# Local attention of the last feed-forward stage: softmax division on GpSimd ahead of the mix, the mix with features on partitions, no transpose of its output, a new order on all engines

## What was changed

1. The sum of each row of exponentials is made by a VectorE reduction of `prob` (128 x 512) instead of by a column of ones in v; VectorE's division of the mixed output is gone, and GpSimd multiplies `prob` by the reciprocal (`even`) before it is transposed.
2. In `mix` v is now the stationary operand and the transposed probabilities move, so the output has features on partitions. Its transpose on TensorE (`turn_o`) is gone, ScalarE copies the mix's output straight to `oT`, and `wo` is loaded in four pieces in the order of heads that comes out of it.
3. The transposition of the probabilities, the copy of them and the mix belong to the tile two back instead of one, the projection's wait lies one step later, and the exponentials are taken one step after the scores. The lists of `step` of ScalarE, VectorE, GpSimd and TensorE are reordered, and three waits are added (`turn_p` and `scores` on `shifted`, `mix` on `o_copied`).

```diff
--- before.py
+++ after.py
@@ -2268,37 +2268,42 @@
         cos, sin = st.sb("cos", [P, 2, W3]), st.sb("sin", [P, 2, W3])
         by, by_swapped = st.sb("by", [P, 2, W3]), st.sb("by_swapped", [P, 2, W3])
         loads = [(wq, d["l3f_wq"][layer]), (wk, d["l3f_wk"][layer]), (wv, d["l3f_wv"][layer]),
-                 (wo, d["l3f_wo"][layer]), (cos, d["c_cos"]), (sin, d["c_sin"]), (by, d["l3f_scale"][layer]),
+                 (cos, d["c_cos"]), (sin, d["c_sin"]), (by, d["l3f_scale"][layer]),
                  (by_swapped, d["l3f_scale_swapped"][layer])]
+        loads = [(tile[:], src) for tile, src in loads]
+        for half in range(2):
+            for u in range(2):
+                loads.append((wo[half * S:half * S + S, 2 * u:2 * u + 2],
+                              d["l3f_wo"][layer][u * S:u * S + S, (u + half) % 2:G:2]))
         hs, hT = ([st.sb(f"{n}{j}", [P, P]) for j in range(4)] for n in ("hs", "hT"))
         sq, scaled, turned, sines = (st.two(n, [P, 2, INNER]) for n in ("sq", "scaled", "turned", "sines"))
         length, rlen = st.two("length", [P, 2 * HEADS3]), st.two("rlen", [P, 2 * HEADS3])
         error = st.two("error", [P, 2 * HEADS3])
         qkT = st.two("qkT", [P, 2, G, P])
-        vd = [st.sb(f"vd{j}", [P, 2, G, W3 + 1]) for j in range(4)]
+        vd = [st.sb(f"vd{j}", [P, 2, G, W3]) for j in range(4)]
         prob, pT = st.two("prob", [P, G, 2, S]), st.two("pT", [P, G, P])
-        top, inv = st.two("top", [P, 2, G]), st.two("inv", [P, 2, G])
-        o, oT = st.two("o", [P, INNER]), st.two("oT", [P, G, P])
-        loaded, ready, ones_set, tiles_free, lengths_seen = (
-            st.sem(n) for n in ("loaded", "ready", "ones_set", "tiles_free", "lengths_seen"))
+        top, total, inv = st.two("top", [P, 2, G]), st.two("total", [P, HEADS3]), st.two("inv", [P, HEADS3])
+        oT = st.two("oT", [P, G, P])
+        loaded, ready, zeroed, tiles_free, lengths_seen = (
+            st.sem(n) for n in ("loaded", "ready", "zeroed", "tiles_free", "lengths_seen"))
         h_in = [st.sem(f"h_in{j}") for j in range(4)]
         (h_turned, h_copied, qk_made, squared, summed, floored, logged, rooted, root_squared, unit_made, factor_made,
          refined, scaled_qk, cosed, sined,
          rotated, qk_turned, q_copied, qk_copied, v_made, v_kept, scored, max_done, shifted, exped, p_turned, p_copied, mixed,
-         inverted, o_done, o_turned, o_copied, out_done, added) = (
+         totalled, inverted, evened, o_copied, out_done, added) = (
...
 
         made, keyed, tried, used = m.A[0], m.A[1], m.B[0], m.B[1]
         banks = lambda x: x[:].rearrange("p (u c) -> p u c", u=2)
         sim = banks(tried)[:, :, 0:G * S].rearrange("p u (g k) -> p u g k", g=G)
         turned_p = banks(tried)[:, :, G * S:CH]
-        out = banks(used)[:, :, 0:G * (W3 + 1)].rearrange("p u (g w) -> p u g w", g=G)
-        turned_o, projected = used[:, 0:CH], used[:, CH:CH + P]
+        out = banks(used)[:, :, 0:2 * P].rearrange("p u (g q) -> p u g q", g=2)
+        projected = used[:, CH + 2 * P:CH + 3 * P]
         turned_h, made_v = keyed[:, CH:CH + P], keyed[:, 0:CH]
         heads = lambda x: x.rearrange("p n (h w) -> p n h w", h=HEADS3)
         made_heads = made[:].rearrange("p (n h w) -> p n h w", n=2, h=HEADS3)
...
@@ -2347,9 +2352,10 @@
                     act.copy(pT[j % 2][:].rearrange("p (n g) q -> p n (g q)", n=2), turned_p).then_inc(p_copied, 1)
 
                 def copy_o(it, j):
-                    act.wait_ge(o_turned, done(it, j))
+                    act.wait_ge(mixed, done(it, j))
                     act.wait_ge(out_done, done(it, j, 2))
-                    act.copy(oT[j % 2][:].rearrange("p g q -> p (g q)"), turned_o).then_inc(o_copied, 1)
+                    act.wait_ge(added, done(it, j, 1))
+                    act.copy(oT[j % 2][:].rearrange("p (u g) q -> p u g q", u=2), out).then_inc(o_copied, 1)
 
                 def exps(it, j):
                     act.wait_ge(shifted, done(it, j))
...
 
                 def step(it, j):
+                    at4(it, j, 2, squares)
                     at4(it, j, 0, copy_qk)
-                    at4(it, j, -1, copy_p)
+                    at4(it, j, -2, copy_p)
+                    at4(it, j, -1, exps)
+                    at4(it, j, 1, values)
+                    at4(it, j, 4, copy_h)
                     at4(it, j, -2, copy_o)
-                    at4(it, j, 4, copy_h)
-                    at4(it, j, 1, values)
-                    at4(it, j, 0, exps)
-                    at4(it, j, 3, squares)
                     at4(it, j, 2, root)
 
                 steps4(act, step)
@@ -2421,18 +2425,16 @@
                     dve.wait_ge(out_done, done(it, j))
                     dve.tensor_tensor(y[:, t, :], y[:, t, :], projected, ALU.add).then_inc(added, 1)
 
-                def outputs(it, j):
-                    dve.wait_ge(mixed, done(it, j))
-                    dve.reciprocal(inv[j % 2][:], out[:, :, :, W3]).then_inc(inverted, 1)
-                    dve.wait_ge(inverted, done(it, j))
-                    dve.wait_ge(o_turned, done(it, j, 2))
-                    dve.tensor_tensor(o[j % 2][:].rearrange("p (g u w) -> p u g w", g=G, u=2), out[:, :, :, 0:W3],
-                                      inv[j % 2][:, :, :, None].broadcast_to([P, 2, G, W3]), ALU.mult)\
-                       .then_inc(o_done, 1)
+                def totals(it, j):
+                    dve.wait_ge(exped, done(it, j))
+                    dve.tensor_reduce(total[j % 2][:], prob[j % 2][:].rearrange("p g u k -> p (g u) k"), AX, ALU.add)\
+                       .then_inc(totalled, 1)
+                    dve.wait_ge(totalled, done(it, j))
+                    dve.wait_ge(evened, done(it, j, 2))
+                    dve.reciprocal(inv[j % 2][:], total[j % 2][:]).then_inc(inverted, 1)
...
                 dve.wait_ge(loaded, 16 * len(loads))
                 dve.scalar_tensor_tensor(cos[:], cos[:], 256.0, by[:], ALU.mult, ALU.mult).then_inc(ready, 1)
                 dve.scalar_tensor_tensor(sin[:], sin[:], 256.0, by_swapped[:], ALU.mult, ALU.mult).then_inc(ready, 1)
@@ -2441,10 +2443,10 @@
                 def step(it, j):
                     at4(it, j, 2, cosines)
                     at4(it, j, 2, sine_terms)
+                    at4(it, j, -3, add)
+                    at4(it, j, -1, totals)
+                    at4(it, j, 2, lengths)
                     at4(it, j, 0, shift)
-                    at4(it, j, -2, add)
-                    at4(it, j, 2, lengths)
-                    at4(it, j, -1, outputs)
 
                 steps4(dve, step)
 
@@ -2482,11 +2484,17 @@
                     pool.tensor_scalar(length[j % 2][:], length[j % 2][:], 3e38, 1e-24, ALU.min, ALU.max)\
                         .then_inc(floored, 1)
 
+                def even(it, j):
+                    p = prob[j % 2][:].rearrange("p g u k -> p (g u) k")
+                    pool.wait_ge(inverted, done(it, j))
+                    pool.tensor_tensor(p, p, spread_heads(inv[j % 2][:], S), ALU.mult).then_inc(evened, 1)
+
                 def step(it, j):
                     at4(it, j, 1, refine)
                     at4(it, j, 1, scale)
                     at4(it, j, 2, rotate)
                     at4(it, j, 2, floor)
+                    at4(it, j, -1, even)
 
                 steps4(pool, step)
 
@@ -2503,17 +2511,12 @@
                     last.then_inc(qk_turned, 1)
 
                 def turn_p(it, j):
-                    pe.wait_ge(exped, done(it, j))
+                    pe.wait_ge(evened, done(it, j))
+                    pe.wait_ge(shifted, ahead(it, j, 1))
                     for g in range(G):
                         last = pe.transpose(turned_p[:, g // 2, g % 2 * P:g % 2 * P + P],
                                             prob[j % 2][:, g].rearrange("p u k -> p (u k)"), m.ident[:])
                     last.then_inc(p_turned, 1)
-
-                def turn_o(it, j):
-                    pe.wait_ge(o_done, done(it, j))
-                    for g in range(G):
-                        last = pe.transpose(turned_o[:, g * P:g * P + P], o[j % 2][:, g * P:g * P + P], m.ident[:])
-                    last.then_inc(o_turned, 1)
 
                 def make_qk(it, j):
                     pe.wait_ge(h_copied, done(it, j))
@@ -2522,7 +2525,8 @@
                     pe.matmul(made[:, CH:2 * CH], hT[j][:], wk[:], start=True, stop=True).then_inc(qk_made, 1)
 
                 def scores(it, j):
-                    pe.wait_ge(p_copied, done(it, j, 1))
+                    pe.wait_ge(p_copied, done(it, j, 2))
+                    pe.wait_ge(shifted, done(it, j, 1))
                     pe.matmul(banks(tried)[:, 0, 0:G * S], m.ident_bf[:], repeat_heads(m.causal_bf[:], G),
                               start=True, stop=False)
                     pe.wait_ge(qk_copied, done(it, j))
@@ -2560,30 +2564,31 @@
 
                 def mix(it, j):
                     pe.wait_ge(v_kept, done(it, j))
```

(54 more changed lines are left out.)

## What the kernel has to compute

```python
# last block of the network, applied to the layer-normed x (128 sequences, 64 rows, 128 features), DEPTH = 2
h = shift_token(x)                       # second half of the features comes from the row before
q, k, v = split(h @ wqkv)                # 8 heads of 64 features each
q = l2norm(q) * q_scale;  k = l2norm(k) * k_scale
q, k = rotary_xpos(q, k)                 # x * cos * scale + rotate_half(x) * sin * scale
sim  = einsum('bhwid,bhwjd->bhwij', q * 8, k)        # causal within a window of 64
attn = softmax(where(mask, -max, sim), axis=-1)
o    = einsum('bhwij,bhwjd->bhwid', attn, v)
x = x + o @ wo
# then a gated GELU feed-forward on shift_token(x), outside the change
```

## The kernel as it stood

| what | value |
|---|---|
| time, median of 3 (lowest to highest) | 3853.03 us (3847.81 to 3855.29) |
| the profiled execution: its own time, its span | 3858.39 us, 3856.4 us |
| mean granted TensorE clock | 0.918 |
| PE (TensorE matmuls) busy over the span | 3265.1 us, 85% |
| DVE (VectorE) busy over the span | 2689.2 us, 70% |
| ACT (ScalarE) busy over the span | 1699.6 us, 44% |
| POOL (GpSimd) busy over the span | 1182.0 us, 31% |

### One profiled run, no edit

The page is one execution under the profiler, slowest core; times in us unless marked ns, Lnnn a source line. Parts: engine busy times, 40 slices in busy tenths (PEclk is TensorE's granted clock), DMA queues, the critical chain, the costliest instruction groups (busy, mean ns, idle before and its releaser), DMA issues. The chain is left out here.

```text
span 3856.4 us, 91767 instructions
## 1 busy us (share of the span) xinstructions
PE 3265.1 (85%) x32139; PEld 2272.1 (59%) x32139; DVE 2689.2 (70%) x5549; ACT 1699.6 (44%) x3176; POOL 1182.0 (31%) x1464
## 2 busy tenths in 40 slices
PE   3687999998888892799859996499997979999876
PEld 1455777877666441666646663266665546666644
DVE  7676655555878779788767767677776547777655
ACT  1333233233777354655412223266664326666521
POOL 1664100001222000144300003177764117777510
PEclk8767999998999896899869998799999989999998
DMA  4211000000000014011100003100000110000011
GB/s 132 66 41 49 0 0 0 0 0 8 13 13 12 1 74 188 24 45 45 35 0 1 0 0 97 35 10 9 9 9 13 30 28 10 8 9 9 3 37 56
DMA packets 163481, 107.86 MB, mean 28 GB/s; under 512 B 91390, under 2 KB 151980, under 8 KB 162348
## 3 DMA queue, kind: packets, MB, share of 16 engines
q1 hardware_dynamic: 161788, 104.02, 9.2%
q10 hardware_dynamic: 1584, 2.44, 0.2%
HBM read 68.52 MB, written 16.78 MB: 22 GB/s over the span
## 5 line engine op out<-in xcount | busy, mean ns | idle before, releaser
L2476 POOL TENSOR_TENSOR la_turned<-la_turned,la_sines 128x1024 f32<-128x1024 f32 x128 | 301.9, 2359 | 142.4 <-DVE la_sines L2402 142.4
L2470 POOL TENSOR_TENSOR la_scaled<-la_turned,la_rlen 128x1024 f32<-128x1024 f32 x128 | 243.7, 1904 | 16.9 <-POOL la_rlen L2463 13.5
L2372 ACT ACTIVATE la_sq<-A 128x1024 f32<-128x1024 f32 x128 | 131.3, 1025 | 105.9 <-PE A L2522 79.5
L916 PE MATMUL B<-l0f_mixed,l0f_sums 128*128 128x256 f32 x768 | 176.2, 379 | 0.0
L2394 DVE TENSOR_TENSOR la_turned<-A,la_cos 128x1024 f32<-128x1024 f32 x128 | 155.5, 1215 | 29.2 <-issue 14.7
L2356 ACT ACTIVATE la_prob<-la_prob 128x512 f32<-128x512 f32 x128 | 80.7, 630 | 205.5 <-DVE la_prob L2415 205.5
L2412 DVE TENSOR_REDUCE la_top<-B 128x8 f32<-128x512 f32 x128 | 88.6, 692 | 108.4 <-PE B L2535 108.4
L2710 ACT ACTIVATE gg_gate<-B,gg_b 128x512 f32<-128x512 f32 (+1 forms) x96 | 65.9, 687 | 211.5 <-PE B L2736 211.5
L916 PEld LDWEIGHTS B<-l0f_mixed,l0f_sums 128*128 128x128 f32 x768 | 145.9, 190 | 19.8
L2407 DVE TENSOR_REDUCE la_length<-la_sq 128x16 f32<-128x1024 f32 x128 | 155.2, 1212 | 0.0
L1386 POOL COPY l1x_vd<-half 128x16 f32<-128x16 f32 x8 | 1.2, 213 | 490.9 <-POOLq L48 490.9
(11 more groups left out here) (467 smaller groups left out, 9287.7 us busy)
## 6 DMA issues: line engine op xcount, KB each, us to landing
l1f_spill<-l1f_work SPq DMA_DIRECT2D x16, 768.0 KB, 3.3
l1f_xT<-l1f_spill SPq DMA_DIRECT2D x16, 768.0 KB, 5.9
l2x_ctx<-in_ctx SPq DMA_DIRECT2D x128, 64.0 KB, 2.2
memory_vd<-vd SPq DMA_DIRECT2D x64, 68.0 KB
X<-in_x SPq DMA_DIRECT2D x4, 1024.0 KB, 6.2
gates_rows<-in_ctx_rows SPq DMA_DIRECT2D x16, 256.0 KB, 2.8
memory_ctxT<-in_ctxT SPq DMA_DIRECT2D x64, 64.0 KB, 1.8
l1x_ctxT<-in_ctxT SPq DMA_DIRECT2D x64, 64.0 KB
```

The costliest lines, as they stand in the source:

```text
L916: last = pe.matmul(bank[:, o * H:o * H + H], weights[:, k, o * P:o * P + P], x[:, k], start=(k == 0), stop=(k == 1))
L2372: act.activation(sq[j % 2][:].rearrange("p n c -> p (n c)"), made[:], ACT.Square).then_inc(squared, 1)
L2470: pool.tensor_tensor(by_head(scaled), by_head(turned), spread_heads(rlen[j % 2][:], W3), ALU.mult)\
L2476: pool.tensor_tensor(turned[j % 2][:], turned[j % 2][:], sines[j % 2][:], ALU.add)\
```

## Measured

New time over old: 0.9844, so faster.

The kernel after takes 3791.84 us (median of 4 runs, 3789.10 to 3795.97) against 3853.05 us for the kernel before (4 runs): ratio 0.9844, 95% interval 0.9827 to 0.9861, so 61 us or 1.6% faster.

A forecast was written before the change was run, and what follows sets the result against it. The prediction took TensorE to bound the changed function, and a tile to fall to 7.07 us: 0.37 us saved times 128 is 47 us, less 3 us for filling and draining, so 3853 - 47 + 3 = 3809 us, range 3782 to 3858.

The forecast's parts named there:

- TensorE set the pace before: In the changed function of the old kernel, TensorE was the limit: busy 99.51 of 100 us, 7.44 us a tile.
- the prediction's central term: On TensorE, dropping the four transposes of the mixed output was priced at 0.43 us a tile.
- the change takes only the transposes from TensorE: On TensorE's list, only the four transposes go, 0.43 us; the mix keeps 32 passes, of 64 columns instead of 65.
- VectorE trades one pass for another: On VectorE, one pass over 512 columns replaces another, priced at 0.69 us; its load stays near 79% of the old period.
- GpSimd stays under TensorE: GpSimd gains a 512-column product of about 0.95 us, reaching 6.2 us a tile plus gaps, under TensorE's 7.0.
- the ring of squares, cosines, sines, rotation, floor and root: Across engines, the new order closes a dependent cycle: 6.4 us of work plus six handovers, about 7.0 to 7.1 us.
- The sum: Over the whole kernel, 0.37 us a tile times 128 saves 47 us; filling and draining costs 3: 3809 us.
- The way to be slower: In the changed function, GpSimd's list or the dependent cycle takes 7.6 us a tile: about 3876 us; chance of slower 0.13.

## Review

### Why the prediction was right in its direction and short in its size

**The main cause.** The 61 us come from TensorE, whose own work for a tile (matmuls added up from start to start, waits left out) fell from 7.36 to 6.71 us: 0.44 by the four transposes of the mixed output and 0.21 by the order. The order gives the larger part of the time: with TensorE's new order alone, and every transpose and the old division kept, the kernel took 3814.71 us against 3849.52, 35 us less. The removed transposes count because of it: with three of the four left out the old order gained 12 us (3852.10 to 3840.34 us) and the new one 39 us (3814.71 to 3775.35 us). The division on GpSimd gives a part back: with half of it left out the kernel after took 3773.25 us, 19 us less than with all of it; and the new order with one transpose and VectorE's old division took 3775.35, 16 us less than the kernel after. The other parts of the change, ScalarE's and VectorE's new lists and the probabilities held for one step more, were not run by themselves.

**That TensorE set the pace before** held only in part. It was busy for 99.51 us of 100, but such a share contains short waits: a matmul's recorded length covers the gap to the next (the turned q: 1.09 us recorded, 0.93 to the next start). The values need ScalarE's copy of the turned q. Counted from the start of the turning of q, TensorE's own work ahead of the values took 1.80 us, this copy was done after 1.77, and the values started at 1.91; with three transposes left out they started at 1.80 and not at 1.47 (means over some 30 tiles). So the prediction's central term, four transposes at 0.43 us off every tile, was the right price of the work and the wrong price of its removal in that place: 12 us for three of them, not 41. It came true only since the projection of an older tile, 0.99 us of work that needs nothing fresh, moved into that gap. The Trainium skill, in "TensorE: Matmul & The Clock Gate", section "Step-by-step: what each phase is for", says that matmuls stay in program order and only weight loads are pulled ahead. The traces agree: from 3180 to 3400 us TensorE's groups of matmuls start in the order of the kernel's list in all eight of them.

**That the change takes only the transposes from TensorE** was the step that missed most. The prediction gave the order no gain, only a cost. Besides the 0.44 us of transposes, TensorE's list lost 0.21 us a tile because the mix stands next to the scores: scores to next group 0.62 to 0.52 us, mix 0.63 to 0.58, the turned q 0.93 to 0.87. The products with q and k shift 0.1 us between each other and cancel. The old form of the mix shows the same distances when it stands behind the scores (0.52 and 0.58), so they come from the order and not from the exchanged operands. Scores and mix run in 64x64 blocks; before, each stood alone between groups of 128x128. The Trainium skill, in "TensorEngine Tiling (Array Packing)", section "Key Properties", says that changing the tiling mode drains TensorE; these distances agree, at some 0.1 us for the change behind the scores, but no run separates this reason from others. This gain alone brings nothing: with the mix behind the scores but the projection ahead of them in the same step, the kernel took 3854.24 us. ScalarE's squares wait for the product with k, which now stands right ahead of the turned q, and the copy of q behind them was done 2.17 us after the start of the turning instead of 1.77, later by what TensorE had saved. In the order of the kernel after, the copy is as late when the old work is kept (2.18), but the projection of an older tile fills the time until it is done. The older tile's projection ahead of the values with the mix left in its old place was not run.

**That VectorE trades one pass for another** held: its reduction of the probabilities takes 0.68 us and the division it lost 0.69.

**That GpSimd stays under TensorE** was wrong. The prediction put it at 6.2 us and gaps, below TensorE's 7.0. The product over 512 columns took 1.04 us, not 0.95, since half the columns cost more than half of 1.90; and the steps of 16 columns take 0.28 to 0.42 us from start to start, not the 0.2 they are busy. In sum its list takes 6.94 us, and 0.04 of waits for the sines make it 6.98, within 0.01 the period of the kernel after, while TensorE needs 6.71. With the transposes of the probabilities doubled the time rose by 18 us only, and not by 58 (0.45 us times 128), so TensorE has 0.28 us to spare.

**That the ring of squares, cosines, sines, rotation, floor and root sets 7.0 to 7.1 us** named a real ring with too large a number. In the kernel after it is hidden under GpSimd's list in three tiles of four. With the division halved, three tiles of four take 6.74 to 6.79 us, GpSimd waits for the sines, VectorE for the squares and ScalarE for the floor: these waits close the ring, at 6.76 us. The fourth tile takes 7.12, as ScalarE starts its list of four tiles over ahead of the squares. That it is this ring that stops that kernel is argued from its waits and was not tested by itself.

**The sum.** Predicted 0.37 us a tile times 128, less 3: 44 us. Measured in the trace: 0.51 us a tile in the middle of the function (7.51 to 6.99; the prediction took 7.44 for the first, from instructions counted in 100 us), which is 66 us for 128 tiles; and only 58.4 us over both runs of the function. So filling and draining took back about 7.5 us, not 3; some 4 of them lie ahead of the first matmul, which came 9.4 us after the function's first instruction before and 11.3 and 11.6 after. In the times it is 61 us. That the forecast came within 17 us is partly luck: the price of the transposes was too high for their place, the saving of the order was missing, GpSimd's list was too short and the ring too long, and these errors cancel in part. The way to be slower, GpSimd or the ring at 7.6 us, did not come about, but GpSimd's list did become the longest: by an estimate from the 61 us over 128 tiles, 0.5 us more on it would have cost the whole gain.

### What to carry to other kernels

An engine that is 99% busy can still have no gain to give at one place. Before pricing a removed piece of work, look at what the instruction behind it waits for, and whether that wait ends any sooner; if not, put work there that is ready. Groups that use the array in the same blocks are worth trying next to each other, but look at who needs the work that moves behind them: here it made ScalarE's squares late. And where work is moved to an idle engine, add up that engine's list from start to start with the small steps at their real distance; here an engine that was busy 70% of the time became, with one product more, the slowest of all.

### What the runs showed of the hardware

- On GpSimd a product with a broadcast factor took 0.61 us for 128x256, 1.04 for 128x512 and 1.90 for 128x1024: 0.43 us per 256 columns and about 0.18 fixed. A sum of two full operands took 2.36 us for 128x1024.
- The scores, a group of 32 matmul records in 64x64 blocks, took 0.51 us to the next start when the mix, another such group, followed, and 0.62 when the projection (128x128) did. The mix took 0.63 ahead of the turned q and 0.58, standing behind the scores, ahead of the product with q.
- Where an engine's list of four tiles starts over, its next instruction came 0.27 us (TensorE, kernel before) and 0.28 us (ScalarE, kernel after) late, with no engine named that it waited for.
- Unchanged code ahead of the changed function ran 11 us apart in the two profiles at granted clocks of 0.91 and 0.97 from 1000 to 1300 us, so the span of one profile should not be compared with another's without its stretches.
